# The second mask of two pairs in eight made by GpSimd in the second heads' attention

## The edit

`BY_POOL` names pairs 3 and 6 of a round. For these GpSimd does the subtraction into `under`, after VectorE's `above` of the pair, and after the mixing of the round before; VectorE leaves them out. TensorE waits for GpSimd's count as well, before pair 3 and before the last two pairs. Shapes, types and buffers are as they were, and the counts of `mask_done` are adapted.

```diff
--- before.py
+++ after.py
@@ -789,6 +789,10 @@
         acc = [pr.ps(f"acc{k}", [P, 2, PARTS, W]) for k in range(TH)]
         a_loaded = [pr.sem(f"a_loaded{u}") for u in range(2)]
         raw_done, mask_done, mask_used = pr.sem("raw_done"), pr.sem("mask_done"), pr.sem("mask_used")
+        pool_under_done = pr.sem("pool_under_done")
+        BY_POOL = (3, 6)
+        DVE_MASKS = 2 * PAIRS - len(BY_POOL)
+        upto = [2 * (jp + 1) - sum(b <= jp for b in BY_POOL) for jp in range(PAIRS)]
         sums_done, sums_read, mix_done, out_done = (pr.sem(n) for n in ("sums_done", "sums_read", "mix_done", "out_done"))
         order, order_mix = pr.sem("order_out"), pr.sem("order_mix")
         hid_stored = [pr.sem(f"hid_stored{u}") for u in range(2)]
@@ -844,8 +848,9 @@
                     edge = adjT[:, 2 * jp:2 * jp + 2, half * NH:(half + 1) * NH]
                     dve.wait_ge(raw_done, 2 * (PAIRS * r + jp) + 2)
                     nc.vector.tensor_tensor(above[m][:], above[m][:], edge, ALU.min).then_inc(mask_done, 1)
-                    dve.wait_ge(mask_done, 2 * (PAIRS * r + jp) + 1)
-                    nc.vector.tensor_tensor(under[m][:], edge, above[m][:], ALU.subtract).then_inc(mask_done, 1)
+                    if jp not in BY_POOL:
+                        dve.wait_ge(mask_done, DVE_MASKS * r + upto[jp] - 1)
+                        nc.vector.tensor_tensor(under[m][:], edge, above[m][:], ALU.subtract).then_inc(mask_done, 1)
 
             def out(r):
                 u = r % 2
@@ -871,7 +876,16 @@
 
         @block.gpsimd
         def _(pool):
+            def unders(r):
+                half = r % HALVES
+                for jp in BY_POOL:
+                    m = jp % NB
+                    pool.wait_ge(mask_done, DVE_MASKS * r + upto[jp])
+                    nc.gpsimd.tensor_tensor(under[m][:], adjT[:, 2 * jp:2 * jp + 2, half * NH:(half + 1) * NH], above[m][:],
+                                            ALU.subtract).then_inc(pool_under_done, 1)
+
             pool.sem_inc(mix_done, 2)
+            unders(0)
             for r in range(ROUNDS):
                 h, u, t0 = r // HALVES, r % 2, r % HALVES * TH
                 link = Link(pool, order_mix, r)
@@ -882,6 +896,8 @@
                     pool.wait_ge(out_done, r - 1)
                 nc.gpsimd.tensor_tensor(q[u][:], both[:, :, 0, :], both[:, :, 1, :], ALU.add).then_inc(mix_done, 1)
                 pool.wait_ge(mix_done, r + 3)
+                if r + 1 < ROUNDS:
+                    unders(r + 1)
 
         @block.tensor
         def _(pe):
@@ -906,12 +922,15 @@
                         pe.wait_ge(sums_read, r * TH + (k + 1))
                         zeros(k, True)
                     for jp in range(PAIRS - LATE):
-                        pe.wait_ge(mask_done, r * (2 * PAIRS) + (2 * jp + 2))
+                        pe.wait_ge(mask_done, r * DVE_MASKS + upto[jp])
+                        if jp in BY_POOL:
+                            pe.wait_ge(pool_under_done, r * len(BY_POOL) + (BY_POOL.index(jp) + 1))
                         for j in (2 * jp, 2 * jp + 1):
                             for k in range(TH):
                                 ins = products(h, j, k)
                         ins.then_inc(mask_used, 1)
-                    pe.wait_ge(mask_done, r * (2 * PAIRS) + 2 * PAIRS)
+                    pe.wait_ge(mask_done, r * DVE_MASKS + DVE_MASKS)
+                    pe.wait_ge(pool_under_done, r * len(BY_POOL) + len(BY_POOL))
                     for k in range(TH):
                         for j in range(2 * (PAIRS - LATE), NT):
                             ins = products(h, j, k)
```

## The program it belongs to

```python
Wh = jnp.einsum('nf,hfd->hnd', x, W)
e_src = jnp.einsum('hnd,hd->hn', Wh, a1)
e_dst = jnp.einsum('hnd,hd->hn', Wh, a2)
e = jax.nn.leaky_relu(e_src[:, :, None] + e_dst[:, None, :], ALPHA)
e = jnp.where(adj[None] > 0, e, NEG)
att = jax.nn.softmax(e, axis=-1)
h = jnp.einsum('hnm,hmd->hnd', att, Wh)
```

## The kernel as it stood

| what | value |
|---|---|
| time, median of 3 runs | 3890.22 us (3885.02 to 3893.01) |
| profiled execution: its time, its span | 3890.57 us, 3888.7 us |
| PE, DVE busy, share of the span | 83%, 64% |
| ACT, POOL busy, share of the span | 37%, 13% |
| L846: count, busy, mean | 128, 178.8 us, 1397 ns |
| L848: count, busy, mean | 128, 169.6 us, 1325 ns |
| first and last start of L848 | 2664.8 us, 3133.4 us |

### One profiled run, no edit

How to read it: one execution, slowest core, us unless ns; L and a number is a source line. 1 busy time by engine, 2 the same in 40 slices (tenths; PEclk the granted TensorE clock), 3 DMA queues, 4 the chain that set the end, 5 groups by cost and what they waited for, 6 DMA issues and landing times. The chain is left out here.

```text
span 3888.7 us, 70809 instructions
## 1 busy us (share of the span) xinstructions
PE 3226.4 (83%) x27568; PEld 2182.9 (56%) x27568; DVE 2489.2 (64%) x3520; ACT 1452.3 (37%) x1961; POOL 497.8 (13%) x602
## 2 busy tenths in 40 slices
PE   3698989987696799997778995665958979999999
PEld 3378977973344544444546563335857856644444
DVE  6637973983335888713999997358988944223333
ACT  4238863961233223323232310127656634211111
POOL 0002000000122500102512121120111110000000
PEclk9899999998897899998899997787989989999999
DMA  6106110113325300003422220441010131111120
GB/s 221 56 22 222 54 27 33 43 41 121 137 89 179 117 22 17 22 17 106 157 89 92 92 87 33 188 162 39 30 33 26 31 124 66 56 72 57 61 71 30
DMA packets 165500, 305.42 MB, mean 79 GB/s; under 512 B 65128, under 2 KB 90600, under 8 KB 157800
## 3 DMA queue, kind: packets, MB, share of 16 engines
q1 hardware_dynamic: 138608, 215.78, 16.7%
q0 software_dynamic: 26768, 88.10, 5.9%
HBM read 205.07 MB, written 97.71 MB: 78 GB/s over the span
## 5 line engine op out<-in xcount | busy, mean ns | idle before, releaser
L1477 PE MATMUL o<-Xa,WT 128*128 128x512 f32 x1024 | 446.1, 594 | 0.0
L680 PE MATMUL acc<-R,M 128*128 x12288 | 397.5, 194 | 18.3 <-DVE M L630 15.7
L680 PEld LDWEIGHTS acc<-R,M 128*128 128x128 bf16 x12288 | 388.0, 98 | 31.7 <-issue 27.1
L1634 DVE SCALAR_TENSOR_TENSOR below<-E,th 128x2048 bf16<-128x2048 f32 x160 | 386.7, 2472 | 1.4
L1501 PE MATMUL zps<-XW,edges 128*128 128x256 bf16 x3072 | 347.7, 277 | 46.5 <-DMA edges<-tiles_dram 18.0
L892 PE MATMUL acc<-R,above 128*128 x2048 | 365.4, 250 | 24.9 <-DVE under L848 24.6
L696 ACT ACTIVATE M<-arow,fac 128x2048 bf16<-128x2048 f32 x192 | 365.4, 2000 | 10.1 <-DMA arow<-arow_dram 10.1
L892 PE MATMUL acc<-R,under 128*128 x2048 | 364.5, 249 | 0.0
L1501 PEld LDWEIGHTS zps<-XW,edges 128*128 128x128 bf16 x3072 | 304.2, 99 | 93.1 <-issue 47.6
L832 ACT ACTIVATE above<-arow,fac 128x1024 bf16<-128x1024 f32 x256 | 277.9, 1140 | 137.2 <-PE acc L892 127.6
L1477 PEld LDWEIGHTS o<-Xa,WT 128*128 128x128 f32 x1024 | 193.6, 191 | 240.2 <-issue 240.2
(11 more groups left out here) (335 smaller groups left out, 4907.5 us busy)
## 6 DMA issues: line engine op xcount, KB each, us to landing
edges<-tiles_dram SPq DMA_DIRECT2D x64, 512.0 KB, 3.7
arow<-arow_dram SPq DMA_DIRECT2D x24, 1024.0 KB, 4.9
raw<-in_adj SPq DMA_DIRECT2D x16, 1024.0 KB, 4.8
a<-in_adj SPq DMA_DIRECT2D x16, 1024.0 KB, 6.8
XW<-parts SPq DMA_DIRECT2D x16, 768.0 KB, 8.2
seq_dram<-seq POOLq DMA_DIRECT2D x32, 256.0 KB, 2.3
seq<-seq_dram SPq DMA_DIRECT2D x64, 128.0 KB, 2.2
tiles_dram<-adjT POOLq DMA_DIRECT2D x16, 512.0 KB, 9.1
```

The costliest lines, as they stand in the source:

```text
L680: ins = nc.tensor.matmul(acc[t // per][:, t % per].rearrange("p v w -> p (v w)"), M[m][:, t * P:(t + 1) * P], R[:, bass.ds(j, 1), p, cols( ...
L1477: ins = nc.tensor.matmul(o[:], WT[u % 2][:, j, :], Xa[:, j, :], start=(j == 0), stop=(j == NT - 1))
L1634: ins = nc.vector.scalar_tensor_tensor(out=junk[u], in0=Ev[:, u, :], scalar=th[:, u:u + 1], in1=Ev[:, u, :], op0=ALU.is_ge, op1=ALU.mult, ...
```

## Measured

Slower: a run takes 2.2% more time than it did.

| | before | changed |
|---|---|---|
| time, median of 4 runs each | 3890.16 us (3885.02 to 3893.01) | 3973.72 us (3971.17 to 3975.95) |
| ratio | 1 | 1.0217, 95% interval 1.0204 to 1.0230 |
| profiled span | 3888.7 us | 3972.0 us |
| the masks' `under`: VectorE, mean | 1325 ns (x128) | 1865 ns (x96) |
| the masks' `above`: VectorE, mean | 1397 ns (x128) | 1565 ns (x128) |

What follows compares the result with a forecast made beforehand. It took VectorE to set the pace: about 9 us of blocked masks less 2.4 us saved gives 6 to 7 us a round, taken as 5.6 for VectorE's own waits; over 16 rounds 90 us, so 3980 us, between 3925 and 4020.

Steps and rivals of the forecast that it cites:

- VectorE sets the pace: Where the change acts, VectorE is busy for 27.66 of a steady 28.00 us, TensorE for 26.82 at full clock.
- VectorE's 2.4 us a round: Two subtractions of 1.2 us each leave VectorE in every round for GpSimd, saving VectorE 2.4 us.
- the 1.2 us of TensorE's idle time: Part of VectorE's 2.4 us a round held sure to be gained if GpSimd's subtraction doesn't block masks.
- strongest way to the other side: GpSimd's subtraction doesn't block bf16 masks and ends before TensorE needs it: 20 to 39 us gained, about 3860 us; faster: 0.04.
- the engines take turns: VectorE's masks and GpSimd's operations each do their whole work after the other ends, through an exclusive lock on the shared port pair.
- GpSimd's price: GpSimd's subtraction of 2048 elements takes 3.9 to 4.9 us, at 1.9 to 2.4 ns each, if bf16 goes no faster than f32.
- The alternative of half that time: bf16 passes GpSimd at twice the rate: 2.3 us an op, a round about 2.3 us longer, 37 us in all, 3927 us.
- About 9 us a round of masks kept out: Two GpSimd subtractions keep VectorE's masks out for about 9 us in each round.
- The 5.6 us a round: Net growth taken for each of 16 rounds, from VectorE's 6 to 7 us; 90 us over the kernel.
- The 1 us taken off for waits of VectorE's own: Some blocked time falls on VectorE's own waits, so 6 to 7 us a round is taken as 5.6.
- TensorE's wait for pair 3: TensorE waits about 4 us for pair 3's second mask and can't hide VectorE's longer round.
- the last pairs did not wait for pair 6: The forecast had the last pairs wait for pair 6, with the bank-by-bank tail still to come.

## Afterwards

### Why the prediction was right, and where its terms were off

The main cause of the 83.6 us: while GpSimd makes a subtraction that reads two tiles, VectorE's masks stand still, and VectorE was the engine that paced a round. Two subtractions of 3.9 to 4.1 us a round on GpSimd come in for two of 1.22 us taken away from VectorE, 5.3 us by the trace of one round, against 5.4 us by which a steady round grew (26.3 to 31.75 us). With each subtraction replaced by two fills that only write, 3.66 us together, the kernel took 3915.2 us in place of 3973.7; with two subtractions a round added to the kernel before, whose result no one waits for, it took 4013.2 us in place of 3887.5, the median of the kernel before beside it. The first takes away 58.5 us, both the blocked masks and the 1.0 us by which GpSimd's own start waits for VectorE; the second shows that GpSimd's subtractions cost more than the whole 83.6 us where nothing is late and no relief stands against them. With the late masks but without the blocking 27.7 us of cost are left; in the changed kernel that price adds nothing that was seen, as VectorE's own account makes up the growth of a round.

Point by point:

- That VectorE sets the pace was right, but by less than its 27.66 us in 28 suggest. With two subtractions a round left out on both engines, the kernel won 10.5 us; VectorE's 2.4 us a round became 0.9, since TensorE, busy for 25.1 of 25.4 us, took over. Even the 1.2 us of TensorE's idle time in a stretch of 28, which it called sure, was more than that. The prediction's strongest way to the other side, a gain of 20 to 39 us, was too large by a factor of about two to four: its upper end took the busier of two nearly equally busy engines for the only one.
- That the engines take turns instruction by instruction, read from four rows of the kernel before, was right: a mask opened beside a subtraction ends 1.1 us after it.
- GpSimd's price, 3.9 to 4.9 us for 2048 bf16 elements, held at its lower end: 3.9 us from the end of VectorE's mask, 4.07 us with VectorE idle at its start. The upper end came from a product of 1040 elements with a record of 2.50 us, which held a wait for VectorE: in the changed kernel the same product, opened first, took 1.95 us. The alternative of half that time fell.
- About 9 us a round of masks kept out was high; it is 8.0 us of work by GpSimd, which VectorE shows as 5.5 us of blocked masks and 2.2 us in which it had nothing to do. The 5.6 us a round that remained came to 5.2 on average over 16 rounds, and 90 us to 83.6. That it fits so well is in part luck. The 1 us taken off for waits of VectorE's own had nothing to fall on, since VectorE was idle for 0.3 us of a round before, and the 2.2 us are a new wait; it made up for the 1 us by which the 9 us were too high.
- TensorE's wait for pair 3, put at 4 us, is 3.5 us. It isn't an added cost: with the TensorE waits filled with products of zeros, so that its clock stayed up and buffers came back sooner, the changed kernel still took 3970.2 us. It fell within the time that VectorE lost. And the last pairs did not wait for pair 6, as the prediction had it, but 1.2 us for VectorE's delayed mask of pair 7.
- What it left out is the clock after a stall. In the changed kernel it is worth 3.5 us, within the spread of the runs. With pair 6 alone moved the kernel took 63.7 us more than before, and products of zeros ahead of TensorE's wait, which kept the clock up, took 21.6 us off that, because there the half clock falls on the products on which the sums of the round wait. Pair 6 alone therefore costs three quarters of what both pairs cost (63.7 of 83.6 us), not half.

Left open: why some stalls of 3.5 us were followed by the half clock and others not (in the changed kernel the one that ended at 2770.78 us was, the one that ended at 2737.99 us was not); and how the 125.7 us of the added subtractions divide between masks kept out (2 x 3.4 us a round is 109 us) and the lower clock, with VectorE's new waits that it may cause.

### To carry to other kernels

Before moving an elementwise operation from VectorE to an idle GpSimd, look in the trace for a place where both already work at once: if one's record ends about one usual duration after the other's, they take turns, and the price of the move is GpSimd's duration less VectorE's, paid by VectorE. Price the relief too, by the next engine's idle time in a steady stretch: here TensorE was idle for 1.0 us of a round, and the relief was worth 0.9 us, not 2.4. And place a delay where TensorE isn't about to start the products that the rest of the round hangs on, since a stall there is paid again at the lower clock.

### What the runs showed of the hardware

- A GpSimd subtraction of two bf16 tiles of 128x2048 takes 3.9 to 4.1 us, 1.9 to 2.0 ns an element, where VectorE takes 1.22 us. The f32 product of 1040 elements took 1.95 us, 1.9 ns an element: the bf16 operation was no faster by the element. The subtraction of the edges from themselves ran for 3.45 us after VectorE's mask had ended; why less is not known.
- A GpSimd fill of 128x2048 bf16 takes 1.80 us and leaves VectorE's masks of two SBUF inputs at 1.22 us. For these masks a GpSimd instruction that reads excludes; one that only writes did not.
- In these rows the one that opened first did its work first, and the other's record holds the wait. A mask opened at 2766.85 us beside a subtraction opened at 2765.82 took 4.97 us, and that subtraction, opened beside an earlier mask, took 4.91 us. Who goes first can change: in the kernel before, the first mixing product was on record for 2.50 us and VectorE's f32 product with the reciprocals (L856), opened at the same time on record, for 0.69 us; in the changed kernel the mixing product took 1.95 us and the product with the reciprocals 2.43 us.
- With pair 6 alone moved, TensorE made no products for 3.4 us, and its clock was then granted at 0.50, 1.2 GHz, for the next 5.6 us (a product each 164 ns in place of 85); 18 products of zeros in the gap of each round kept it at 2.4 GHz and won 21.6 us.
